# Score tiles ahead of value sums, a later third norm, biases on VectorE, and fp32 weights in the first step

### What is the reference?

```python
def attn(src):                       # window 256 to each side, no scaling
    q = k = v = heads(src)
    a = softmax(where(valid, q @ k.T, -1e9)) @ v
    x = layernorm(src + a, ln1_g, ln1_b)
    return layernorm(x + relu(x @ W1 + b1) @ W2 + b2, ln2_g, ln2_b)

def ffn(x):
    light = gelu(rms_norm(x) @ w1_l + b1_l) @ w2_l + b2_l
    scores = 50 coordinate-descent iterations on s = x @ routing_token
    routed = x[top 1024 of 2048 by scores]
    heavy  = gelu(rms_norm(routed) @ w1_h + b1_h) @ w2_h + b2_h
    return light + scatter(heavy)

x = _layernorm(x + attn(x))
x = _layernorm(x + ffn(x))
```

### What was edited?

- `tensor_att` issues the score tile before the value sums of the tick.
- The third norm of the light block moves by some three ticks (statistics 4-7 to 7-10, scale 9 to 13, normalized copies 11-14 to 15-18, transposes 17-20 to 19-22, light hidden layer 22 to 23), and the affine pass of `ln1` from 20-27 to 24-31.
- ScalarE's in-place pass of that norm goes; VectorE does it with the light bias (`vector_light_base`), its constant part is added when the light output is read from PSUM, and the routing dot product works on the data before the norm and is scaled afterwards. The heavy bias is added by VectorE (`vector_heavy_base`). The two-row matmuls are gone.
- In the first step the 64 weight tiles are fetched in fp32 (512 KB each) into five staging buffers, cast by VectorE, and the bf16 tile is stored for the later steps. The casts by GpSimd's queue of W1 and W2 are gone.

```diff
...
 NW = 8
+NSTG = 5
 BIG = float(np.float32(2.0) ** 127 * (2.0 - 2.0 ** -7))
...
+    stages = (RB, ST1, RT, G2, O2)
+    stage_of = [n % NSTG if n < 55 else (2, 0, 1)[(n - 55) % 3] for n in range(64)]
+    stage_old = [max([m for m in range(n) if stage_of[m] == stage_of[n]], default=None) for n in range(64)]
...
             wseq.append(("h", s, k))
-            if k == 22 and 1 <= s <= NB_A:
+            if k == 23 and 1 <= s <= NB_A:
                 wseq += [("lh", s - 1, f) for f in range(4)]
...
     def w_wait(te, key):
         n = wpos[key]
-        te.wait_ge(d_w[n % NW].sem, d_w[n % NW].at(n))
+        if n < 64:
+            te.wait_ge(v_wc.sem, v_wc.at(n))
+        else:
+            te.wait_ge(d_w[n % NW].sem, d_w[n % NW].at(n))
...
+    def w_free(e, n):
...
+        old = wseq[n - NW]
+        if old[0] == "h":
+            e.wait_ge(p_h.sem, p_h.at(old[1], old[2]))
+        elif old[0] == "lh":
+            e.wait_ge(p_lh.sem, p_lh.at(old[1], old[2]))
+        elif old[0] == "lo":
+            e.wait_ge(p_ly.sem, p_ly.at(old[1], old[2], "w", old[3]))
+        else:
+            e.wait_ge(p_y.sem, p_y.at(old[1], old[2], "w", old[3]))
+        if n - NW < 64:
+            e.wait_ge(d_wst[n % NW].sem, d_wst[n % NW].at(n - NW))
...
+    def w_home(key):
...
+        if key[0] == "h":
+            f = hidden_at(key[2])
+            return W1d[f * 128:(f + 1) * 128, :], W1b[f * 128:(f + 1) * 128, :]
+        n2 = key[2] * 16 + key[3]
+        return W2d[n2 * 128:(n2 + 1) * 128, :], W2b[n2 * 128:(n2 + 1) * 128, :]
...
     def xslot(b, i):
...
+    def sync_fetch(se, n):
+        if stage_old[n] is not None:
+            se.wait_ge(v_wc.sem, v_wc.at(stage_old[n]))
+        i = stage_of[n]
+        se.dma_start(out=stages[i][:], in_=w_home(wseq[n])[0]).then_inc(d_f[i].mark(n, by=16), 16)
...
+    def sync_keep(se, n):
+        se.wait_ge(v_wc.sem, v_wc.at(n))
+        se.dma_start(out=w_home(wseq[n])[1], in_=w_tile(wseq[n])).then_inc(d_wst[n % NW].mark(n, by=16), 16)
...
+    def sync_first_step(se):
...
+        for n in range(NSTG, 64):
+            sync_keep(se, n - NSTG)
+            sync_fetch(se, n)
+            if n == 60:
+                for dst, src in ((G2, ln2_g), (O2, ln2_b)):
+                    se.dma_start(out=dst[:], in_=src.partition_broadcast(128)).then_inc(
+                        d_ln2.mark("all", by=16), 16)
+        for n in range(64 - NSTG, 64):
+            sync_keep(se, n)
+        se.dma_start(out=RT[:], in_=rtd.partition_broadcast(128)).then_inc(d_ln2.mark("all", by=16), 16)
...
     def sync_weight(se, key):
         n = wpos[key]
...
+        w_free(se, n)
+        if key[1] == 1 and key[0] in ("h", "y"):
+            n0 = wpos[(key[0], 0, *key[2:])]
+            se.wait_ge(d_wst[n0 % NW].sem, d_wst[n0 % NW].at(n0))
         if key[0] == "h":
...
             src = (W1b if s < NB_A else w1hb)[f * 128:(f + 1) * 128, :]
-            if s == 0 and f % 4 == 0:
-                se.wait_ge(d_w1c[f // 4].sem, d_w1c[f // 4].at("all"))
             if s == NB_A and k == 0:
...
                         d_x[g % 12].mark(s + 2, by=16), 16)
+            if s == 0:
+                continue
             if k < 32:
                 sync_weight(se, ("h", s, k))
-                if k == 22 and lb is not None:
+                if k == 23 and lb is not None:
                     for f in range(4):
...
     def gpsimd_program(ge):
...
             gpsimd_turned(ge, 0, p)
-        for g in range(6):
-            ge.wait_ge(d_x[g].sem, d_x[g].at(g // 4))
-        ge.wait_ge(d_b2x.sem, d_b2x.at("all"))
-        for n in (4, 5, 6, 7, 0, 1, 2, 3):
-            gpsimd_cast(ge, W1b, W1d, n, d_w1c[n], "all")
         for p in range(8):
             gpsimd_turned(ge, 1, p)
-        ge.dma_start(out=B2T[0:1, :], in_=b2ld).then_inc(d_rows.mark("rows", by=16), 16)
-        ge.dma_start(out=B2T[1:2, :], in_=b2hd).then_inc(d_rows.mark("rows", by=16), 16)
-        for n in (2, 3, 0, 1, 6, 7, 4, 5):
-            gpsimd_cast(ge, W2b, W2d, n, d_w2c[n], "all")
+        ge.dma_start(out=B2[:], in_=b2ld.partition_broadcast(128)).then_inc(d_rows.mark("light", by=16), 16)
         gpsimd_cast(ge, w1lb, w1ld, 0, d_wlc, "a")
...
                     d_xa[i].mark(lb, by=16), 16)
+        if s == NB_A:
+            ge.wait_ge(v_ap.sem, v_ap.at(lb, 3))
+            ge.dma_start(out=B2[:], in_=b2hd.partition_broadcast(128)).then_inc(d_rows.mark("heavy", by=16), 16)
         if 1 <= s <= 8:
...
     def tensor_att(te, b, k):
...
+        if unit_at(k):
+            tensor_unit(te, b, *unit_at(k))
         if sums_at(k):
             tensor_pv(te, b, *sums_at(k))
-        if unit_at(k):
-            tensor_unit(te, b, *unit_at(k))
...
     def tensor_hidden(te, s, k):
...
                     te.wait_ge(v_relu.sem, v_relu.at(s, tick_of(4 * fb + 2)))
-        if n == 0 and s >= NB_A:
-            te.matmul(PS[:, bk, :], SEL[0:2, 128:256], B2T[0:2, dh * 512:dh * 512 + 512], start=True, stop=False)
         for fs in range(4 * fb, 4 * fb + 4):
...
                           wt[:, (fs % 2) * 512:(fs % 2) * 512 + 512],
-                          start=(n == 0 and fs == 4 * fb and s < NB_A), stop=(n == 7 and fs == 4 * fb + 3))
+                          start=(n == 0 and fs == 4 * fb), stop=(n == 7 and fs == 4 * fb + 3))
             if tt == 3 and fs % 2:
...
                 take(te, ("ly", b, dh, tt), bk)
-                te.matmul(PS[:, bk, :], SEL[0:2, 0:128], B2T[0:2, dh * 512:dh * 512 + 512], start=True, stop=False)
                 for fs in range(4):
...
                     i = te.matmul(PS[:, bk, :], HTL[:, fs * 512 + tt * 128:fs * 512 + tt * 128 + 128],
-                                  wt[:, (fs % 2) * 512:(fs % 2) * 512 + 512], start=False, stop=(fs == 3))
+                                  wt[:, (fs % 2) * 512:(fs % 2) * 512 + 512], start=(fs == 0), stop=(fs == 3))
                     if tt == 3 and fs % 2:
...
             vector_att(ve, 0, k)
+            if k in (24, 30, 36, 42, 48):
+                vector_cast(ve, (k - 24) // 6)
         ve.wait_ge(d_const.sem, d_const.at("small"))
...
+    def vector_cast(ve, n):
...
+        i = stage_of[n]
+        ve.wait_ge(d_f[i].sem, d_f[i].at(n))
+        if n >= NW:
+            w_free(ve, n)
+        ve.tensor_copy(w_tile(wseq[n]), stages[i][:]).then_inc(v_wc.mark(n), 1)
...
     def vector_step(ve, s):
...
             vector_route(ve, s, k)
+            if s == 0 and k + NSTG < 64:
+                vector_cast(ve, k + NSTG)
             if lb is not None:
...
                     vector_affine(ve, "ln2", lb, k, 1)
-                if 4 <= k < 8:
-                    i = k - 4
+                if 7 <= k < 11:
+                    i = k - 7
                     ve.wait_ge(d_xa[i].sem, d_xa[i].at(lb))
...
                     vector_aggr(ve, "ln3", lb, i)
-                if k == 9:
+                if k == 13:
                     vector_scale(ve, "ln3", lb, lb - 1 if lb else None)
-                if k == 10:
+                if k == 14:
                     vector_scale3(ve, lb)
-                if 12 <= k < 16:
-                    vector_dot(ve, lb, k - 12)
+                if 11 <= k < 15:
+                    vector_dot(ve, lb, k - 11)
+                if k == 16:
+                    vector_dot_scale(ve, lb)
+                if 20 <= k < 24:
+                    vector_light_base(ve, lb, k - 20)
                 if k == 31:
...
                             x = xtile(lb, tt, dh * 512, dh * 512 + 512)
-                            ve.tensor_tensor(x, PS[:, banks.get(("ly", lb, dh, tt), 0), :], x, ALU.add).then_inc(
+                            ve.wait_ge(v_ap.sem, v_ap.at(lb, tt))
+                            ve.scalar_tensor_tensor(x, PS[:, banks.get(("ly", lb, dh, tt), 0), :],
+                                                    NBI["ln3"][:, tt:tt + 1], x, ALU.add, ALU.add).then_inc(
                                 v_z.mark(lb, dh, tt), 1)
...
                     vector_scale(ve, "ln4", lb, lb - 1 if lb else None)
-            if s < NB_A and 20 <= k < 28:
-                i, part = divmod(k - 20, 2)
-                if k == 20:
+            if s < NB_A and 24 <= k < 32:
+                i, part = divmod(k - 24, 2)
+                if k == 24:
                     ve.wait_ge(s_nb.sem, s_nb.at("ln1", s, 3))
...
                     vector_scale(ve, "ln1", s + 1, s)
+            if s >= NB_A and k - (22 if s == 20 else 33) in range(4):
+                vector_heavy_base(ve, s, k - (22 if s == 20 else 33))
             if k in ranks:
...
     def vector_dot(ve, b, i):
-        ve.wait_ge(s_ap.sem, s_ap.at("ln3", b, i))
+        ve.wait_ge(v_ag.sem, v_ag.at("ln3", b, i))
         r, t = b // 4, 4 * (b % 4) + i
...
             ve.wait_ge(junk[0].sem, junk[1])
-        ve.scalar_tensor_tensor(JK[:], xtile(b, i), 1.0, RT[:], ALU.mult, ALU.mult,
+        ve.scalar_tensor_tensor(JK[:], xtile(b, i), AGG["ln3"][:, 2 * i:2 * i + 1], RT[:], ALU.subtract, ALU.mult,
```

(71 more changed lines are left out.)

4 lines of the change are left out of this document (removed).

### Where does the old version spend its time?

The page is one execution under the profiler, slowest core; times in us unless marked ns, Lnnn a source line. Parts: engine busy times, 40 slices in busy tenths (PEclk is TensorE's granted clock), DMA queues, the critical chain, the costliest instruction groups (busy, mean ns, idle before and its releaser), DMA issues.

```text
span 4108.2 us, 69436 instructions; the slowest of 8 cores (4092.6 to 4108.2 us)
## 1 busy us (share of the span) xinstructions
PE 3643.7 (89%) x21840; PEld 1727.1 (42%) x21840; DVE 2156.9 (53%) x5267; ACT 1646.3 (40%) x2409; POOL 266.0 (6%) x384
## 2 busy tenths in 40 slices
PE   4269989898999989889898989898898999999998
PEld 2134444444444444434343444444443344444443
DVE  3035555655666665686766567776643542162111
ACT  4133544435454443536353453535224333322221
POOL 2000000000000000000000000000000001110000
PEclk9779999999999999999999999999999999999999
DMA  9966586866858677675646665554575666665664
GB/s 168 148 128 167 160 218 182 202 212 153 228 162 218 182 201 213 161 212 151 189 149 190 176 191 190 143 178 132 163 226 165 190 196 198 197 203 165 190 185 134
DMA packets 338530, 741.12 MB, mean 180 GB/s; under 512 B 39682, under 2 KB 55492, under 8 KB 337092
## 3 DMA queue, kind: packets, MB, share of 16 engines
q1 hardware_dynamic: 288996, 591.95, 46.8%
q0 software_dynamic: 49184, 144.73, 18.7%
HBM read 671.49 MB, written 136.35 MB: 197 GB/s over the span
## 4 chain that ended last, share of the span: by engine, by line
PE 68%; DVE 12%; issue 6%; ACT 6%; DMA 5%; another core or an unknown queue 2%; DVEq 0%; SPq 0%; ACTq 0%; POOLq 0%; POOL 0%
PE ps L692 27%; PE ps L670 23%; PE ps L622 5%; PE ps L649 3%; PE ps L728 3%; DMA X<-x 3%; PE ps L711 3%; DVE BNSln L866 3%; DMA W<-W1b 2%; PE ps L605 2%; ACT P L1155 2%; DVE X L858 2%; DVE X L908 2%; ACT X L1176 1%
## 5 line engine op out<-in xcount | busy, mean ns | idle before, releaser
L670 PE MATMUL ps<-XT,W 128*128 128x512 bf16 x6144 | 1448.7, 388 | 149.2 <-DMA W<-W1b 124.7
L692 PE MATMUL ps<-W,HT 128*128 128x512 bf16 x6144 | 1420.7, 382 | 20.8 <-DVE X L908 18.6
L670 PEld LDWEIGHTS ps<-XT,W 128*128 128x128 bf16 x6144 | 579.4, 99 | 878.6 <-issue 258.7
L1155 ACT ACTIVATE P<-ps,NSH 128x1024 bf16<-128x1024 f32 (+2 forms) x640 | 668.5, 1046 | 608.9 <-PE ps L622 601.0
L692 PEld LDWEIGHTS ps<-W,HT 128*128 128x128 bf16 x6144 | 572.8, 98 | 704.7 <-issue 84.5
L622 PE MATMUL ps<-XTA 64*128 64x384 f32 (+3 forms) x1792 | 330.5, 414 | 116.6 <-ACT P L1155 105.3
L866 DVE BATCH_NORM_STATS2 BNSln<-X 128x6 f32<-128x512 f32 x576 | 375.9, 680 | 47.8 <-DMA X<-x 36.5
L1067 DVE TENSOR_SCALAR HT<-ps,B1C 128x512 bf16<-128x512 f32 x256 | 190.5, 744 | 372.2 <-PE ps L670 371.6
L1265 ACT ACTIVATE HT<-ps,B1HC 128x512 bf16<-128x512 f32 x256 | 173.5, 687 | 386.0 <-PE ps L670 385.3
L649 PE MATMUL ps<-V,P 128*128 128x65 bf16 x4736 | 238.0, 198 | 89.1 <-DVE P L820 82.6
L649 PEld LDWEIGHTS ps<-V,P 128*128 128x128 bf16 x4736 | 217.0, 100 | 226.2 <-issue 130.1
(11 more groups left out here) (103 smaller groups left out, 2301.1 us busy)
## 6 DMA issues: line engine op xcount, KB each, us to landing
W<-W1b SPq DMA_DIRECT2D x512, 256.0 KB, 4.0
W<-W2b SPq DMA_DIRECT2D x512, 256.0 KB, 3.7
W<-w1hb SPq DMA_DIRECT2D x256, 256.0 KB, 3.1
W<-w2hb SPq DMA_DIRECT2D x256, 256.0 KB, 3.2
X<-x SPq DMA_DIRECT2D x64, 512.0 KB, 8.8
X<-x POOLq DMA_DIRECT2D x64, 512.0 KB, 7.6
z<-X SPq DMA_DIRECT2D x64, 512.0 KB, 6.6
out<-X SPq DMA_DIRECT2D x64, 512.0 KB, 6.3
```

What stands on the lines that cost most here:

```text
L670: i = te.matmul(PS[:, bk, :], wt[:, ds * 128:ds * 128 + 128], XT[:, ds * 512:ds * 512 + 512], start=(ds == 0), stop=(ds == 7))
L692: i = te.matmul(PS[:, bk, :], HT[:, fs * 512 + tt * 128:fs * 512 + tt * 128 + 128], wt[:, (fs % 2) * 512:(fs % 2) * 512 + 512], start=(n = ...
L1155: sa.activation(pv[:, :, c0:c1], PS[:, b0:b0 + 2, c0:c1], AF.Exp, bias=NSH[:, 0:1], scale=1.0).then_inc(s_exp.mark(b, p, u), 1)
```

### How fast was the old version?

| | before |
|---|---|
| median of 3 runs | 4110.31 us (4106.29 to 4560.07) |
| profiled execution, its own time | 4109.76 us |
| its span, the slowest core | 4108.2 us (cores 4092.6 to 4108.2) |
| granted TensorE clock of the cores | 0.962 to 0.966 |
| TensorE busy | 3643.7 us (89%) |
| VectorE busy | 2156.9 us (53%) |
| ScalarE busy | 1646.3 us (40%) |
| moved by DMA | 741.12 MB, mean 180 GB/s |

### What was predicted before the run?

The prediction took TensorE, busy for 89% of the span, as the bound. First step 90, bias matmuls 45, order and norm 20: 4110 - 90 - 45 - 20 = 3955 us, range 3895 to 4015.

### What happened to the run time?

Run time went down by 5.4%.

| | before | after |
|---|---|---|
| median, with the kernel before beside it | 4110.31 us | 3890.12 us (undisturbed executions 3872.44 to 3892.55, their median 3887.69) |
| ratio after/before, 95% interval | | 0.9455 (0.9393 to 0.9516) |
| the same kernel, measured again later | 4102.94 us | 3862.96 us (3858.92 to 3869.0), ratio 0.9422 (0.9404 to 0.9441) |
| profiled execution, its own time | 4109.76 us | 3887.69 us |
| its span, slowest core | 4108.2 us | 3886.1 us (cores 3847.6 to 3886.1) |

The kernel is 5.5% faster, 220 us in the medians. In some executions the cores of a die ran at a lower clock; ratios, intervals and times called undisturbed leave these out, while a plain median is over all executions.

The account below looks back on a forecast made before the run.

Parts of the forecast that it names:

- First step: First dense step: fetching W1b tiles in fp32 with VectorE casts saves 80 us of waits and some 10 us by better clock.
- The length of the fetch: First step: 48 MB take 156 us; with next x tiles, transfers need nearly the step's length, 165 us without waits.
- 308 GB/s at full share: Hardware queue's rate while busy, from 591.95 MB at 46.8% of 16 engines' span; used to price the first step's 48 MB.
- the 30 us: First step: about 30 us of waits expected to stay or to arise behind the casts in VectorE's order.
- Bias matmuls: Light and heavy outputs: 192 two-row matmuls leave TensorE, each priced at 236 ns like a 128x512 matmul, saving 45 us.
- Order and norm: From 420 to 3000 us: score tiles in front give the mask more time, but the exponential waits once in five ticks; 20 us.
- The other side: First step at the first 110 us' 164 GB/s: 48 MB take 293 us, VectorE stalls hold masks, about 4120 us; slower 0.02.

### Why was the prediction right in direction and too small?

The main cause of the measured gain of 220 to 240 us is not one but three, of like size, and each was shown by a run. The dense steps' waits on VectorE and ScalarE: with the third norm at its old ticks and its in-place passes on ScalarE again, the kernel takes 3971 us instead of 3863, so they gave 108 us. The first step: fetching its weights in fp32, with nothing else changed, takes the kernel before from 4101.88 to 4018.81 us, 83 us. The two-row bias matmuls: issued again, they take 3863 to 3938 us, 75 us. The order of score tile and value sums, the change named first, gave nothing: alone it costs 8 us (ratio 1.0021, 1.0009 to 1.0033). Together these are 258 us where 240 were measured, so the sum of the parts is good to no more than some 20 us.

The forecast was 3955 us, 155 less; measured were 3890 and, later again, 3863 us. Both lie below its range, 3895 to 4015, by 5 and by 32 us.

*First step, forecast 90 us: the size held, in part by luck.* The forecast set 277 us before against 165 after, allowed 30 us for late tiles, and added 10 for the clock. It measured 83 us at the end and 95 to 100 in the step. The length of the fetch was right: with it the step takes 159.5 to 166.4 us, at a DMA share of 0.93 to 0.95, and the forecast's 308 GB/s at full share held (286 GB/s at a share of 0.94, 298 at 0.93, so 304 and 320). Two other terms were off and nearly cancel. The step before took 261.8 us and not 277. And the 30 us did not come inside the step: VectorE waited some 33 us for fetches in the kernel after, but TensorE for no weights there. It waited 19.5 us for W1b tiles in the second step, where the kernel before had no such wait. The cast had to leave the DMA queues for this. The Trainium skill, "DMA: Bandwidth & Descriptors", section "SWDGE vs HWDGE vs iDMA", ties a cast during a DMA to GpSimd's queue; the traces agree: the casts of the kernel before are issued from GpSimd's queue, the software_dynamic queue q0 fell from 144.73 to 128.47 MB without those of W1 and W2, and the fp32 fetches of 512 KB are issued by SyncE.

*Bias matmuls, forecast 45 us: mis-sized term, 75 us.* The step that failed was pricing a two-row matmul like its neighbours, at the 236 ns that a 128x512 matmul of the hidden layer takes (1448.7/6144). In the stream it costs 0.42 us: 1.29 us from one to the next, with four full ones of 0.216 us between. The loads of a heavy step in the kernel before show it as well:

```profile
3434.01 0.09 PEld L689 LDWEIGHTS ps<-B2T,SEL 2*128 2x128 bf16 x1 [0.42 <-issue]
3434.33 0.55 PEld L692 LDWEIGHTS ps<-W,HT 128*128 128x128 bf16 x4 [0.23 <-issue]
3435.30 0.09 PEld L689 LDWEIGHTS ps<-B2T,SEL 2*128 2x128 bf16 x1 [0.42 <-issue]
```

The two-row load begins only after 0.42 us of idle time, and the next full load after another 0.23 us, where loads of full rows run ahead beneath the matmuls. In dense steps 3 to 15, counted from 1, of the kernel before 41.7 us of idle time stood ahead of 104 such loads, 0.4 us each, none of it in the matmul's own 385 ns. The Trainium skill, "TensorE: Matmul & The Clock Gate", section "LDWEIGHTS (loading the stationary operand)", says that a load's time goes by its columns and not by its rows; the trace agrees, 2x128 took 0.09 us and 128x128 about 0.10 us, so the price is not in the load but in where it may start. The Trainium skill, same page, section "The mechanism", says that a load is pulled ahead of matmuls in flight when its row group doesn't conflict with theirs or when it goes to the background weight buffer. The trace agrees in so far as loads of all 128 rows followed each other every 0.215 us under matmuls of all 128 rows; the two-row load and the full one behind it were not pulled ahead. The number of rows is what sets these two loads apart from their neighbours; no run varied it, so that the change of rows is the reason is argued.

*Order and norm, forecast 20 us: the step that failed.* The forecast counted the two waits in the dense steps, 87.2 us for the exponential and 63.1 us for the mask, and gave most of it up, because score tiles in front leave the distance between them as it is. As to the order that was right, and even generous: the exponential now waits for value sums of its own tick (65 times, 210.5 us of ScalarE's idle time, in the kernel before with the order changed alone, though most of it took the place of waits for the score tile), and the swap costs 8 us. The mask, which the forecast expected to get more time, gained 6 us by the order (63.1 to 57.4 us). But the later norm had no working of its own in the 20 us, and the removal of ScalarE's four passes of 1.23 us a step was no term of the sum at all, without a reason given; the two together gave 108 us. The trace of before shows what the norm held. VectorE at the start of a dense step (start us, us, line, [idle before, releaser]), and the value sums that end it:

```profile
575.30 1.27 DVE L866 BATCH_NORM_STATS2 BNSln<-X 128x6 f32<-128x512 f32 x2
...
577.67 1.29 DVE L866 BATCH_NORM_STATS2 BNSln<-X 128x6 f32<-128x512 f32 x2 [0.47 <-DMA X<-x]
...
580.91 1.29 DVE L866 BATCH_NORM_STATS2 BNSln<-X 128x6 f32<-128x512 f32 x2 [0.79 <-DMA X<-x]
...
584.84 1.29 DVE L866 BATCH_NORM_STATS2 BNSln<-X 128x6 f32<-128x512 f32 x2 [2.15 <-DMA X<-x]
...
587.00 0.48 DVE L820 TENSOR_TENSOR P<-P,MK 128x256 bf16<-128x256 bf16 x2
...
587.64 0.71 PE L649 MATMUL ps<-V,P 128*128 128x65 bf16 x10 [7.99 <-DVE P L820]
```

L866 is the statistics of the added x: each but the first waits for its transfer, 0.47, 0.79 and 2.15 us, behind the eight affine passes of the block. The masks of the attention (L820) stand behind them in VectorE's order, so TensorE, at L649, is held for 7.99 us. The kernel after at the same place:

```profile
471.60 0.48 DVE L856 TENSOR_TENSOR P<-P,MK 128x256 bf16<-128x256 bf16 x2
...
472.00 1.28 DVE L902 BATCH_NORM_STATS2 BNSln<-X 128x6 f32<-128x512 f32 x2
...
475.26 1.28 DVE L902 BATCH_NORM_STATS2 BNSln<-X 128x6 f32<-128x512 f32 x2
...
476.77 0.27 DVE L856 TENSOR_TENSOR P<-P,MK 128x256 bf16<-128x256 bf16 x1
476.85 0.36 PEld L689 LDWEIGHTS ps<-V,P 128*128 128x128 bf16 x10
```

The statistics (L902) begin three ticks later and find their x landed (VectorE's idle time for it fell from 36.5 to 9.9 us over the whole trace), and two masks (L856) come ahead of the first and one behind the second; TensorE takes its value sums without a stop. With the old ticks put back the mask waits are 65.2 us again, and the time rises from 3863 to 3915 us. ScalarE's passes did the same to the exponential: put back, TensorE's waits for it rise from 58.1 to 87.6 us and the kernel by 40 us, in one undisturbed execution.

*What took some of it back.* TensorE now waits 62.8 us for W1b tiles in dense steps 3 to 15, 45.1 when measured again, 12.8 before, and 19.5 more in the second step. From the chain of waits of the kernel after (start us, us, what):

```profile
481.38 0.82 PE ps L710 x3
482.26 27.32 DMA W<-W1b
509.83 3.57 PE ps L710 x8
```

A transfer of 256 KB is on its way for 27.32 us, where the median is 4.2. These waits shrink to 8.9 us when the norm is put back at its old ticks. All but 1.0 us of them lie before 1560 us, and the casts of the heavy weights (1024 KB each, two a step in the second to ninth step) are issued in GpSimd's queue from 302 to 1533 us, two of them at 480 us, just ahead of the transfer shown. That these transfers hold the tiles back is argued from the coincidence; no run took them away.

*The other side, 4120 us* if the first step ran at the 164 GB/s of the prologue: it did not, 286 GB/s. The prologue moved 164 GB/s at a share of 0.96 with another mix of transfers, and its rate did not carry over to fetches of 512 KB.

### What carries over to other kernels?

Price a small matmul by the distance between its neighbours in the timeline, weight loads included, and not by its columns: two rows cost 0.42 us here, a full one 0.216. When an engine off the critical path waits for a transfer in program order, look at what stands behind that wait: three short waits for transfers, 3.4 us in sum, stood in front of a mask for which TensorE waited 7.99 us, and moving the waiting work three ticks later and the other engine's passes away gave more (108 us) than the large and visible idle time of the start (83 us). Before giving a buffer's user an earlier place in a tick, count buffers: with eight of them, the exponential of the earlier tile waited for the value sums of its own tick.

### What did the runs show of the hardware?

- A 2x512 matmul among matmuls of 128x512 costs 0.42 us, twice a full one; its weight load and the following one don't run ahead (0.42 and 0.23 us idle), while full ones follow one another every 0.215 us. Issued again, 192 of them cost 75 us of the kernel's time.
- Fetches of 512 KB in fp32, with stores of 256 KB beside them, moved 286 to 301 GB/s per core at a DMA share of 0.93 to 0.95, with all eight cores running the same program; the prologue's mix moved 164 GB/s at 0.96.
- The same kernel took 3890 us in its first measurement and 3863 in a later one (its waits for W1b 62.8 and 45.1 us on the slowest cores), while the kernel before took 4102 to 4110 us in all three. The chip of the first measurement is not on record, so the cause stays open; that the faster kernel leans more on transfers would fit, and no run shows it.
